# Held-back loads at the stage seams of a four-layer graph network, one DMA for the kept rows, a ring of 20 terms

## The chip, the cores and the metric

The kernel runs on one core of a Trainium2 chip (trn2). A core has five engines that run side by side: TensorE (PE in the profile), VectorE (DVE), ScalarE (ACT), GpSimd (POOL) and SyncE (SP), which here only issues DMAs. The metric is the device time of one execution in microseconds (us), median of several runs.

## The reference, cut to what matters

Four layers of a graph network on N = 10000 nodes and E = 5000 edges, all rows 512 floats wide. The edges come sorted by their destination `dst`. Each layer adds its output to x:

```python
h = relu(layernorm(x));  agg = segment_sum(h[src], dst, N)            # layer 0, GIN
x = x + (h + relu(bn(relu(bn((h + agg) @ W1 + b1)) @ W2 + b2)))
h = relu(layernorm(x));  x = x + gcn_conv(relu(gcn_conv(h, W1, b1)), W2, b2)   # layer 1
h = relu(layernorm(x))                                                 # layer 2, 64 paths
contrib = path_coeffs[None, :, None] * h[src].reshape(-1, 16, 32)[:, i1] * edge_attr.reshape(-1, 16, 32)[:, i2]
x = x + zeros(N, 512).at[dst].add(edge_out)      # edge_out[:, i3] += contrib
h = relu(layernorm(x))                                                 # layer 3
h_neigh = segment_mean(h[src] - edge_attr, dst) @ WO.T + segment_mean(h[dst] - edge_attr, src) @ WI.T + biases
x = x + prelu(concatenate((h @ WS.T + WS_b, h_neigh), 1) @ mlp_w.T + mlp_b)
```

## The kernel before, in words

**Stages.** The program is a row of stages, each a block of five instruction streams that ends with a barrier of all engines (`nc.Block`), after which the next stage begins: sort_edges (0 to 121 us in the trace), sum_segments "ginseg" (to 214), gin_up (to 710), gin_down and gin_out (to 1297), sum_segments "gcnseg" (to 1386), gcn (to 1682), sum_segments "gcnseg" again (to 1756), gcn (to 2050), path_products (to 2324), sum_messages (to 2668), last_layer (to 2956). Between two stages lies a seam: nothing of the next stage starts before the last engine and the last awaited DMA of the one before. There is no planner; every engine's order is written by hand, and each of SP, POOL and ACT has a queue of its own for the DMAs that it issues. An engine that waits holds everything behind it.

**Shapes.** The 5000 edges are 40 tiles of 128 rows (ET), in 10 groups of 4 tiles (EG, GT); the nodes are 20 groups of 4 tiles (NG), which are 1 MB each. `load_group` (L67) loads one group of x.

**sum_segments (L863 to L1000)** sums the source rows of the edges that share a node. Per group: POOL gathers four tiles (L889), DVE takes their statistics, ACT normalises, PE multiplies by a matrix of equal indices, ACT copies the four results out of PSUM into `out` (L955), SP stores. A node whose edges lie in two tiles needs their sums added across the cut: so SP copies the last row of each of the four tiles, which lie in partition 127, into the small tile `ends` (L996, one 2 KB DMA each, issued as soon as that tile is copied), and then stores the group, 1 MB, to the table `seg_a` (L997). After the tenth group PE multiplies the 40 kept rows by a 40 x 40 matrix (L989), ACT copies the result to `cut_sum`, and the stage ends when the last store has landed.

**gin_up (L1030) and gcn (L1742)** begin with `add_cut_rows` (L798): POOL scatters `cut_sum` onto `seg_a` by an indirect DMA (L800) and waits for its landing. Then, per group of four node tiles, it copies indices (L1094, L1790) and gathers the sums of the tiles (L1098, L1794) from `seg_a`; DVE adds them to the nodes' own rows (L1128, L1820), PE transposes and multiplies. At the same time SP loads the groups of x, up to the depth of its buffers, from the stage's first moment on. In the second gcn it also loads the rows of the residual (`gcn_res`).

**path_products (L1931)** works in 5 batches of 8 tiles. SP loads two small tables, the edge attributes of two batches (`load_attr`, L1976, 2 MB each) and two weights of 1 MB for the next stage (L1981). POOL gathers 40 tiles `path_h` (L1995), 256 KB each, without pause. DVE takes statistics, two groups per batch, makes scale and shift for each group in `norm_coefficients` (L779: six small instructions), ACT applies them (L2080). Then DVE makes 64 products per batch, one for each path (`path_term`, L2053, for all 8 tiles of the batch), into a ring of TERMS = 8 buffers, and PE adds them up in PSUM by two matmuls each (L2122), closes the sums (L2124), and after DVE and ACT have copied them (L2067) multiplies them by a matrix of equal nodes (L2130). POOL scatters the results onto x (L2001) and at the very end the cut rows (`add_cut_sum`, L838).

**sum_messages (L2142)** gathers rows of x at both ends of the edges (L2190), subtracts the attributes (`msg_attr`, L2344, three slots; L2231), sums, and scatters into `sides` (L2200). **last_layer (L2363)** begins with the last four tiles' scatters (L2426; the third waits for the first two to have landed) and the cut rows' (L2429), while SP loads x0 to x3; after all five have landed it loads side0 to side3. DVE adds x's product and side (L2482), ACT makes `last_h` (L2512), PE transposes it (L2554).

**Block end.** By default POOL drains at the end of a block; with `no_gpsimd_drain=True` it does not. Each stage also has `cleanup_on_exit`, which drains each engine and clears the stage's semaphores after the barrier (rows at L1934, L2142 in the trace); the change leaves that.

## Time and profile before

| | |
|---|---|
| median of 3 runs | 2962.17 us (2961.35 to 2964.70) |
| the profiled execution, its own time | 2958.03 us |
| its span, first to last instruction | 2955.9 us |
| mean granted TensorE clock | 0.918 of full |
| PE busy | 2506.4 us, 85% of the span |
| DVE busy | 1883.8 us, 64% |
| ACT busy | 1151.9 us, 39% |
| POOL busy | 988.5 us, 33% |
| moved by DMA | 669 MB, mean 226 GB/s |

How to read it: "busy" is time in which an engine ran an instruction; a wait is not busy. A share is an average over the stages with different limits. In rows, "A<-B" means out of B into A, "L12" the line, and in brackets stands the idle time of that engine before the instruction and what ended it. "POOLq" and "SPq" are the engines' sequencers, which issue DMAs. A granted clock of 1.00 is 2.4 GHz, of 0.50 1.2 GHz.

### The profile page before, as it was taken

The numbers are of one execution on the slowest core, as the hardware profiler recorded it, in microseconds if no ns is written. First come the engines' busy times: TensorE is split into PE (matmuls) and PEld (weight loads), VectorE is DVE, ScalarE is ACT, GpSimd is POOL, SyncE is SP. The second block draws the span as 40 slices with busy tenths as digits, with TensorE's granted clock in tenths as the row PEclk, the third lists the DMA queues.
The fourth block names the chain that finished last, engine by engine and source line by source line (L and its number), as shares of the span: only waits on it lengthen the run. The fifth ranks groups of instructions, "written<-read, shape, count | busy, mean of one in ns | idle before, by whom it ended". The sixth has DMA issues, their size and how long they took to land. (4 is left out here: it accounts for less than half of the span.)

```text
span 2955.9 us, 38326 instructions
## 1 busy us (share of the span) xinstructions
PE 2506.4 (85%) x11495; PEld 1968.5 (67%) x11495; DVE 1883.8 (64%) x4253; ACT 1151.9 (39%) x1921; POOL 988.5 (33%) x964
## 2 busy tenths in 40 slices
PE   6768999998999996444999749997799399996998
PEld 3327888887888886431777517785567288884887
DVE  7556666665645455344888507775887366655887
ACT  2264444444434333345455421111322244433554
POOL 0232111104754003133332243222522457652444
PEclk8779999999999998567999889998899699998999
DMA  3277666665989866987677397996634568766774
GB/s 122 95 268 250 218 218 224 217 227 184 339 320 393 300 222 251 413 298 279 219 232 229 130 333 270 306 312 235 206 71 76 137 145 182 166 107 209 243 246 160
DMA packets 272519, 669.02 MB, mean 226 GB/s; under 512 B 32924, under 2 KB 36195, under 8 KB 259174
## 3 DMA queue, kind: packets, MB, share of 16 engines
q1 hardware_dynamic: 165786, 366.12, 34.5%
q0 software_dynamic: 65792, 178.28, 23.5%
q10 hardware_dynamic: 40800, 122.89, 10.8%
q8 instruction: 70, 1.15, 0.1%
q14 instruction: 71, 0.58, 0.1%
HBM read 382.56 MB, written 284.39 MB: 226 GB/s over the span
## 5 line engine op out<-in xcount | busy, mean ns | idle before, releaser
L154 PE MATMUL gcn_rps<-gcn_wh,gcn_al 128*128 128x512 f32 x632 | 250.4, 396 | 10.6 <-DVE gcn_al L1825 10.6
L154 PE MATMUL up_yps<-up_ah,up_wl 128*128 128x512 f32 (+1 forms) x640 | 247.7, 387 | 1.4 <-DVE up_al L1138 1.4
L154 PE MATMUL down_ps<-down_zh,pool_low 128*128 128x512 f32 (+1 forms) x640 | 246.8, 386 | 2.2 <-DVE down_zl L1584 2.2
L155 PE MATMUL down_ps<-down_zl,pool_high 128*128 128x512 f32 (+1 forms) x640 | 246.6, 385 | 0.0
L156 PE MATMUL down_ps<-down_zh,pool_high 128*128 128x512 f32 (+1 forms) x640 | 246.4, 385 | 0.0
L156 PE MATMUL gcn_rps<-gcn_wh,gcn_ah 128*128 128x512 f32 x632 | 246.4, 390 | 0.0
L155 PE MATMUL gcn_rps<-gcn_wl,gcn_ah 128*128 128x512 f32 x632 | 246.2, 389 | 0.0
L156 PE MATMUL up_yps<-up_ah,up_wh 128*128 128x512 f32 (+1 forms) x640 | 246.0, 384 | 0.0
L155 PE MATMUL up_yps<-up_al,up_wh 128*128 128x512 f32 (+1 forms) x640 | 245.7, 384 | 0.0
L1875 ACT CAST gcn_ah<-gcn_tps 128x512 fp32r<-128x512 f32 x158 | 84.1, 596 | 287.5 <-PE gcn_tps L1908 287.2
L1577 DVE CAST down_zh<-pool_z 128x512 fp32r<-128x512 f32 (+1 forms) x160 | 70.5, 443 | 186.2 <-PE down_ps L156 176.7
L1794 POOL DMA_INDIRECT gcn_agg<-seg_a,gcn_index x158 | 150.7, 954 | 67.5 <-issue 36.0
L1143 DVE BATCH_NORM_STATS2 stats<-up_y 128x512 f32 (+2 forms) x160 | 102.9, 673 | 104.8 <-ACT up_y L1200 104.8
L2122 PE MATMUL path_total<-path_term,ident 128*128 128x256 f32 x640 | 146.6, 391 | 23.4 <-DVE path_term L2053 23.4
L2200 POOL DMA_INDIRECT sides<-means,node x76 | 124.0, 1631 | 93.8 <-DVE means L2246 54.7
L2437 POOL TENSOR_TENSOR means<-last_x,last_side 128x512 f32<-128x512 f32 x79 | 101.8, 1289 | 159.0 <-DVE last_side L2494 159.0
L2122 PEld LDWEIGHTS path_total<-path_term,ident 128*128 128x128 f32 x640 | 119.7, 194 | 50.9 <-issue 31.8
L2053 DVE SCALAR_TENSOR_TENSOR path_term<-path_h,path_coef,path_attr 128x256 f32 x320 | 135.1, 481 | 27.7 <-PE path_total L2122 14.0
L1200 ACT ACTIVATE up_y<-up_yps,up_bias 128x512 f32<-128x512 f32 (+1 forms) x160 | 102.2, 674 | 111.5 <-PE up_yps L156 109.5
L154 PEld LDWEIGHTS gcn_rps<-gcn_wh,gcn_al 128*128 128x128 f32 x632 | 118.8, 188 | 38.5 <-DVE gcn_al L1825 12.2
L1553 ACT ACTIVATE down_y<-down_ps,down_bias 128x512 f32<-128x512 f32 (+1 forms) x80 | 52.7, 679 | 232.9 <-PE down_ps L156 232.9
L1844 DVE SCALAR_TENSOR_TENSOR gcn_tmp<-gcn_rps,dis,gcn_bias 128x512 f32<-128x512 f32 x158 | 110.3, 743 | 46.2 <-PE gcn_rps L156 45.8
(412 smaller groups left out, 6346.7 us busy)
## 6 DMA issues: line engine op xcount, KB each, us to landing
y<-up_y ACTq DMA_DIRECT2D x38, 1024.0 KB, 4.1
pool_z<-y SPq DMA_DIRECT2D x19, 2048.0 KB, 11.3
sides<-down_const SPq DMA_DIRECT2D x20, 1024.0 KB, 13.0
seg_a<-gcnseg_out SPq DMA_DIRECT2D x20, 1024.0 KB, 6.0
up_x<-in_x SPq DMA_DIRECT2D x19, 1024.0 KB, 5.4
x<-up_x SPq DMA_DIRECT2D x19, 1024.0 KB, 4.4
y<-down_y ACTq DMA_DIRECT2D x19, 1024.0 KB, 5.4
pool_z<-y SPq DMA_DIRECT2D x19, 1024.0 KB
```

The costliest lines, as they stand in the source:

```text
L154: nc.tensor.matmul(out, wl, ah, start=first, stop=False)
L155: nc.tensor.matmul(out, wh, al, start=False, stop=False)
L156: return nc.tensor.matmul(out, wh, ah, start=False, stop=last)
L1143: nc.vector.bn_stats(stats[:, m, DS(g, 1), :].rearrange("p o s -> p (o s)"), y[:, m, 0:(TAIL if tail else GR)]).then_inc(measured, 1)
L1200: nc.scalar.activation(y[:, m, 0:cols], y_ps[m % 4][:, 0:cols], ACT.Identity, bias=bias[:, 0, m:m + 1]).then_inc(biased, 1)
L1794: nc.gpsimd.indirect_dma_start(out=agg[:, par, k, :], out_offset=None, in_=t.seg_in, in_offset=bass.IndirectOffsetOnAxis(ap=index[:, par, ...
L1844: nc.vector.scalar_tensor_tensor(tmp[:, k, :], row_ps[k][:], t.dis[:, DS(g * GT + k, 1)], bias[:], ALU.mult, ALU.add).then_inc(scaled, 1)
L1875: nc.scalar.copy(ah[:, par, k], turn_ps[k][:]).then_inc(halved, 1)
L2053: nc.vector.scalar_tensor_tensor(term[:, done % TERMS, :].rearrange("p (t k) -> p t k", k=EXT), h[:, first_col:first_col + BT, DS(one, EXT ...
L2122: nc.tensor.matmul(total[:, DS(segment * (BT * EXT), BT * EXT)], t.ident[:], term[:, done % TERMS, :], start=False, stop=False).then_inc(a ...
L2200: nc.gpsimd.indirect_dma_start(out=table, out_offset=bass.IndirectOffsetOnAxis(ap=t.node[q][:, first + k:first + k + 1], axis=0), in_=out[ ...
L2437: nc.gpsimd.tensor_tensor(out[:, par, k, :], x[:, slot, k, :], side[:, slot, k, :], ALU.add).then_inc(finished, 1)
```

## The change

Six edits, of which three stand in all seams of one kind.

A. In sum_segments the four 2 KB DMAs of a group's last rows become one DMA of 8 KB, issued after the fourth tile's copy.

B. `add_cut_rows` no longer waits. POOL waits for the landing after the first index copy and before the first gather. SP's load of the second group waits for it too, and in gcn the load of the third group also waits for the first group's four gathers.

C. In path_products, the first attribute load waits for the first 8 gathers, and the second and the two weights for all 40. TERMS goes from 8 to 20. Scale and shift of two groups are made in one pass for batches 2 to 4. `ids` is loaded ahead of `coef`.

D. path_products and sum_messages are blocks without POOL's drain. In sum_messages the first attribute load waits for the first group's four gathers, the second and third for the second group's.

E. last_layer's SP order is x0, x1, (two scatters landed) x2, (all five landed) side0, x3, side1 to side3.

```diff
 def add_cut_rows(nc, pl, t, landed):
...
-    pl.wait_ge(landed, 16)
+def norm_coefficients_pair(nc, v, norm, g):
+    y, half = (tile[:].rearrange("p a b -> p (a b)") for tile in (norm.scale, norm.half))
+    mean, var = (norm.mv[:].rearrange("p a b s -> p (a b) s")[:, :, s] for s in range(2))
+    v.wait_ge(norm.rooted, group_done(g + 1))
...
+    link(nc.vector.reciprocal(y, norm.root[:].rearrange("p a b -> p (a b)")))
+    finish_rsqrt(nc, link, y, half, var, LN_EPS)
+    nc.vector.scalar_tensor_tensor(norm.shift[:].rearrange("p a b -> p (a b)"), mean, -1.0, y, ALU.mult, ALU.mult).then_inc(norm.ready, 2)
+    v.sem_inc(norm.step, 5)
...
@@ sum_segments, SP @@
-                    for k in range(GT):
-                        sp.wait_ge(copied, tile_done(g, k))
-                        sp.dma_start(ends[g * GT + k:g * GT + k + 1, :], out[P - 1:P, par, k, :]).then_inc(kept[par], 16)
+                    sp.wait_ge(copied, tile_done(g, GT - 1))
+                    sp.dma_start(ends[g * GT:(g + 1) * GT, :], out[P - 1:P, par]).then_inc(kept[par], 16)
@@ gin_up, SP @@
+                    if isinstance(g, int) and g == 1:
+                        sp.wait_ge(cut_landed, 16)
@@ gin_up and gcn, POOL, between the index copy and the gathers @@
+                    if isinstance(g, int) and g == 0:
+                        pl.wait_ge(cut_landed, 16)
@@ gcn, SP @@
+                    if isinstance(g, int) and g == 1:
+                        sp.wait_ge(cut_landed, 16)
+                    if isinstance(g, int) and g == 2:
+                        sp.wait_ge(gathered[0], 64)
@@ path_products @@
-TERMS = 8
+TERMS = 20
-        with nc.Block() as block:
+        with nc.Block(no_gpsimd_drain=True) as block:
...
+                sp.wait_ge(gathered[1], GT * 16)
                 load_attr(0)
+                for g in range(2, EG):
+                    sp.wait_ge(gathered[g], GT * 16)
                 load_attr(1)
...
-                        for g in (2 * batch + 4, 2 * batch + 5):
-                            norm_coefficients(nc, v, norm, g, g % 2, GT)
+                        norm_coefficients_pair(nc, v, norm, 2 * batch + 4)
@@ sum_messages @@
-        with nc.Block() as block:
+        with nc.Block(no_gpsimd_drain=True) as block:
...
                 for i in range(SLOTS):
+                    sp.wait_ge(x_got[min(i, 1)], GT * 16)
                     load_attr(i)
@@ last_layer, SP @@
-                sp.wait_ge(summed, 16 * (GT + 1))
-                for j in range(4):
+                    if j == 1:
+                        sp.wait_ge(summed, 32)
+                    if j == 2:
+                        sp.wait_ge(summed, 16 * (GT + 1))
+                        load_side(0, 0, False)
+                for j in range(1, 4):
                     load_side(j, j, False)
```

Two places on SP. Semaphores are reused from stage to stage and stand under the name that they had in the first, so the name in brackets tells only that there is a wait, and whether it is another one. At the start of gcn, SP's instructions (L67 is the load of a group of x) before:

```order
L1770 UNCONDITIONAL_BRANCH [waits barrier_Pool_Activation_PE_DVE_SP_release]
L67 DMA gcn_x<-x 128x4x512
L1733 DMA gcn_bias<-in_L_gnn_b 128x512
L67 DMA gcn_x<-x 128x4x512
L67 DMA gcn_x<-x 128x4x512 [waits sort_tabled] x2
```

and in the change:

```order
L1790 UNCONDITIONAL_BRANCH [waits barrier_Pool_Activation_PE_DVE_SP_release]
L67 DMA gcn_x<-x 128x4x512
L1753 DMA gcn_bias<-in_L_gnn_b 128x512
L67 DMA gcn_x<-x 128x4x512 [waits sort_counted]
L67 DMA gcn_x<-x 128x4x512 [waits sort_tabled,sort_tied]
L67 DMA gcn_x<-x 128x4x512 [waits sort_tabled]
```

The order is the same; the second group now waits for the cut rows' landing, the third for the first group's gathers, and the fourth stands behind both.

At the start of last_layer, SP before:

```order
L67 DMA last_x<-x 128x4x512
L2403 DMA last_rest<-in_L_gnn_prelu_a 128x1
L67 DMA last_x<-x 128x4x512 x3
L67 DMA last_side<-sides 128x4x512 [waits sort_arranged]
L67 DMA last_side<-sides 128x4x512 x3
```

and in the change:

```order
L67 DMA last_x<-x 128x4x512
L2432 DMA last_rest<-in_L_gnn_prelu_a 128x1
L67 DMA last_x<-x 128x4x512
L67 DMA last_x<-x 128x4x512 [waits sort_arranged]
L67 DMA last_side<-sides 128x4x512 [waits sort_arranged]
L67 DMA last_x<-x 128x4x512
L67 DMA last_side<-sides 128x4x512 x3
```

Two of the four x loads have moved behind the scatters' waits, one of them behind the first side.

## Rows read from the trace of the kernel before

**Rows 1.** Windows: stretch, length; busy us (count) of PE, PEld, DVE, ACT, POOL; PE clock, DMA share, GB/s.

```profile
1398.00:1409.00 11.00, 0.00 (x0) 0.00 (x0) 0.51 (x1) 2.14 (x4) 7.82 (x9) 0.50 1.03 383
2317.00:2324.50 7.50, 0.00 (x0) 0.00 (x0) 0.00 (x0) 0.00 (x0) 0.00 (x0) 0.50 0.00 0
2664.60:2668.80 4.20, 0.00 (x0) 0.00 (x0) 0.00 (x0) 0.00 (x0) 0.00 (x0) 0.63 0.00 0
```

**Rows 2.** Timeline, seams into gcn: SP and PE at gcnseg's end (start us, us, ...).

```profile
1378.38 3.34 SPq L996 DMA_DIRECT2D gcnseg_ends<-gcnseg_out  x4
1381.77 0.58 SPq L997 DMA_DIRECT2D seg_a<-gcnseg_out  x1
...
1383.03 1.89 PE L989 MATMUL gcnseg_ps<-gcnseg_ends,cut_same 40*40 40x512 f32 x2 [6.55 <-DMA gcnseg_ends<-gcnseg_out]
```

**Rows 3.** Timeline of POOL: index copies after the cut scatter, in gin_up and both gcn.

```profile
221.53 0.64 POOL L1094 COPY up_index<-last 128x4 int32<-128x4 int32 x1 [3.57 <-DMA seg_a<-cut_sum,cut_dest]
...
1397.53 0.18 POOL L1790 COPY gcn_index<-last 128x4 int32<-128x4 int32 x1 [7.19 <-DMA seg_a<-cut_sum,cut_dest]
1398.56 1.03 POOL L1794 DMA_INDIRECT gcn_agg<-seg_a,gcn_index  x1 [0.85 <-POOL gcn_index L1790]
...
1767.60 0.18 POOL L1790 COPY gcn_index<-last 128x4 int32<-128x4 int32 x1 [7.79 <-DMA seg_a<-cut_sum,cut_dest]
```

**Rows 4.** Gathers' landings: L1794 in 1398 to 1403.5, then L889 in 124 to 131.

```profile
DMA to landing us min/median/max: 5.3/6.1/6.4
...
DMA to landing us min/median/max: 3.4/3.6/3.7
```

**Rows 5.** Timeline of DVE: first add in each gcn (in brackets the idle time before).

```profile
1408.49 2.50 DVE L1820 TENSOR_TENSOR gcn_agg<-gcn_agg,gcn_s 128x512 f32<-128x512 f32 x4 [11.31 <-DMA gcn_agg<-seg_a,gcn_index]
...
1777.81 2.50 DVE L1820 TENSOR_TENSOR gcn_agg<-gcn_agg,gcn_x 128x512 f32<-128x512 f32 x4 [17.02 <-DMA gcn_agg<-seg_a,gcn_index]
```

**Rows 6.** path_products' start: timeline of SP and DVE; landings of path_attr, 2050 to 2090.

```profile
2051.53 1.00 SPq L1976 DMA_DIRECT2D path_attr<-attr_sorted  x2
...
2062.86 2.47 DVE L756 BATCH_NORM_STATS2 pathn_stats<-path_h 128x6 f32<-128x512 f32 x4 [7.99 <-DMA path_h<-x,other]
...
2075.80 1.67 DVE L2053 SCALAR_TENSOR_TENSOR path_term<-path_h,path_coef,path_attr 128x256 f32 x4 [3.97 <-ACT path_h L2080]
...
DMA to landing us min/median/max: 13.3/19.7/26.0
```

**Rows 7.** L1995's gathers, 2051 to 2102: duration ns, first and last start.

```profile
L1995 POOL DMA_INDIRECT path_h<-x,other x40: 942/946/1008, 2051.5 to 2100.4; - x40
```

**Rows 8.** Page, costliest groups: the path stage's matmuls and products (busy us, mean ns | idle).

```profile
L2122 PE MATMUL path_total<-path_term,ident 128*128 128x256 f32 x640 | 146.6, 391 | 23.4 <-DVE path_term L2053 23.4
...
L2053 DVE SCALAR_TENSOR_TENSOR path_term<-path_h,path_coef,path_attr 128x256 f32 x320 | 135.1, 481 | 27.7 <-PE path_total L2122 14.0
```

**Rows 9.** Timeline of DVE after the second batch: second group's reciprocal of the pair.

```profile
2169.47 0.18 DVE L789 RECIPROCAL pathn_scale<-pathn_root 128x4 f32<-128x4 f32 x1 [2.95 <-ACT pathn_root L774]
```

**Rows 10.** Timeline of POOL at the path stage's end; of DVE at the messages' start.

```profile
2313.50 1.46 POOL L838 DMA_INDIRECT x<-path_cut_ends,cut_node  x1 [4.18 <-DMA x<-path_h,node]
2325.34 1.87 POOL L2190 DMA_INDIRECT msg_x<-x,other  x1 [10.38 <-POOLq L1934]
...
2343.73 2.73 DVE L2231 TENSOR_TENSOR msg_z<-msg_z,msg_attr 128x512 f32<-128x512 f32 x4 [0.96 <-ACT msg_z L2273]
```

**Rows 11.** The chain that ended last, at the start of last_layer (start us, us, what).

```profile
2672.44 9.58 DMA sides<-means,node
...
2684.14 5.08 DMA sides<-means,node
...
2689.51 3.39 DMA sides<-cut_means,cut_node
2692.91 5.50 DMA last_side<-sides
...
2700.59 1.11 PE last_tps L2554 x4
```

More of the change, by code:

```diff
@@ L801, in add_cut_rows, with link @@
                                  in_=t.cut_sum[:], in_offset=None, compute_op=ALU.add).then_inc(landed, 16)
-    pl.wait_ge(landed, 16)
+def norm_coefficients_pair(nc, v, norm, g):
+    y, half = (tile[:].rearrange("p a b -> p (a b)") for tile in (norm.scale, norm.half))
+    mean, var = (norm.mv[:].rearrange("p a b s -> p (a b) s")[:, :, s] for s in range(2))
+    v.wait_ge(norm.rooted, group_done(g + 1))
+    n = [0]
+    def link(ins):
+        n[0] += 1
+        ins.then_inc(norm.step, 1)
+        v.wait_ge(norm.step, g * 5 + n[0])
+    link(nc.vector.reciprocal(y, norm.root[:].rearrange("p a b -> p (a b)")))
+    finish_rsqrt(nc, link, y, half, var, LN_EPS)
+    nc.vector.scalar_tensor_tensor(norm.shift[:].rearrange("p a b -> p (a b)"), mean, -1.0, y, ALU.mult, ALU.mult).then_inc(norm.ready, 2)
+    v.sem_inc(norm.step, 5)
 def make_cut_sum(nc, ctx, q, ends, name, psum):
@@ L951, in body @@
                     wait_uses(a, stored[par], 16 * i)
-                    wait_uses(a, kept[par], 16 * GT * i)
+                    wait_uses(a, kept[par], 16 * i)
                     for k in range(GT):
@@ L984, in _ @@
                 for par in range(2):
-                    pe.wait_ge(kept[par], 16 * GT * (EG // 2))
+                    pe.wait_ge(kept[par], 16 * (EG // 2))
                 pe.wait_ge(copied, tile_done(EG - 1, GT - 1))
@@ L1792, in fetch @@
                     pl.sem_inc(sent, 1)
+                    if isinstance(g, int) and g == 0:
+                        pl.wait_ge(cut_landed, 16)
                     for k in range(tiles):
@@ L1965, in o_bank @@
             return o[:, 2 * n:2 * n + 2].rearrange("p s t k -> p (s t k)")
-        with nc.Block() as block:
+        with nc.Block(no_gpsimd_drain=True) as block:
             @block.sync
             def _(sp):
+                sp.dma_start(ids[:].rearrange("o a b -> o (a b)"), paths.rearrange("(o a) b -> o (a b)", o=1)).then_inc(consts, 16)
                 sp.dma_start(coef[:], coeffs.rearrange("(o d) -> o d", o=1).to_broadcast([P, PATHS])).then_inc(consts, 16)
-                sp.dma_start(ids[:].rearrange("o a b -> o (a b)"), paths.rearrange("(o a) b -> o (a b)", o=1)).then_inc(consts, 16)
                 def load_attr(batch):
```

## The prediction

> **What bounds the kernel now.** I read the page first and then, stage by stage, the timelines around the seams, because the change touches almost nothing within a stage except in path_products. PE is busy 85% of the span, but at a seam nothing hides anything: the cut rows, the first index copy, the first gathers and the first add come one after the other. Into the first gcn, POOL's first index copy starts at 1397.53 after 7.19 us of waiting for the scattered cut rows, the first gather at 1398.56 [rows 3], and DVE's first add at 1408.49 after 11.31 idle [rows 5]; PE does nothing for all of 1398 to 1409 while the DMA engines are full at 383 GB/s [rows 1]. So the transfers that the first result needs share the engines with loads of x that nobody needs yet. The seam into gin_up has the same chain, with 3.57 us for the cut rows in place of 7.19, and the one into the second gcn has 7.79 [rows 3]. At the two later seams the DMA engines are silent: nothing runs anywhere in 2317.0 to 2324.5 and in 2664.6 to 2668.8 [rows 1]. The last layer's chain is made of transfers alone up to 2698: 9.58, 5.08, 3.39 and 5.50 us [rows 11].
>
> The sum below is made against the profiled execution, 2958.0 us, and moved at the end to the median of the runs, which lies 4.1 us higher.
>
> **A, one DMA for four kept rows (three uses).** The last group's four DMAs take 3.34 us on SP, and the 1 MB store is issued behind them, at 1381.77 [rows 2]. One such DMA is a quarter, 0.84 us, so the store can come at most 2.5 us earlier; the first of the four was issued before ACT had copied the last tile, and the new one waits for that copy, so less than all of it is won. Bounds 0.5 and 2.5 a seam; I take 1.5, near the middle. PE's cut matmul moves with it, since it starts 1.3 us behind the end of the fourth issue [rows 2], and so both candidates for the stage's end move. Inside a stage the earlier store frees `out` sooner; in the second gcnseg I give that 1.0 in all, between 0 and 2. Three seams: -4.5, and -1.0.
>
> **B, the wait for the cut rows moved behind the index copy, and loads held.** What leaves the chain is the copy and the gap after it: 1398.56 - 1397.53 = 1.0 in gcn, and 0.64 + 0.85 = 1.5 in gin_up, whose copy starts at 221.53 and is longer [rows 3]. Nothing is queued behind POOL's wait but the gathers that need it anyway. Behind SP's wait stand all later loads of x.
> Into the first gcn, the cut rows' landing took 7.19 with three loads of x issued beside it, and 3.57 into gin_up [rows 3], where SP issues the second load of x only behind four small tables, so that one load stands beside the scatter. With one load left I take the lower: -3.6, bounds 0 and -4. The first four gathers landed in 5.3 to 6.4 us beside the loads of x and in 3.4 to 3.7 where nothing else ran [rows 4]; the held loads leave them alone, -2.1, bounds 0 and -2.5. What is late next is the second group of x: it arrives after the first group's sums, but a gcn stage spends some 15 us on a group (295 us for 20), so its load has that long, and I cost it at 0.
> Into the second gcn, two loads (x and the residual) are still issued ahead of the wait, so I take less of the 7.79 [rows 3]: -4.0 for cut rows, copy and gathers together, bounds -2 and -7.
> Gin_up -1.5; first gcn -1.0 - 3.6 - 2.1 = -6.7; second gcn -4.0.
>
> A page bears on the gathers. The Trainium skill's "DMA: Bandwidth & Descriptors", section "Anatomy of one DMA — SWDGE (gpsimd) path", gives a transfer from that queue a fixed 2.0 us and then its bytes at 436 GB/s: 2.6 us for the 256 KB of one gather. The rows have 3.4 to 3.7 for it with nothing beside it [rows 4], so the trace does not agree; by the page each gcn seam would give 0.8 us or so more, and the sum would end some 1.6 us lower.
>
> **C, path_products.** *First attributes held.* The gathers start every 1.25 us (40 of them from 2051.5 to 2100.4 [rows 7]), so the eighth starts at 2060.3 and, by the 3.7 us of [rows 4], has landed at 2064.0. The first attribute load took 13.3 us beside the same gathers, the second, behind it, 26.0 [rows 6]. 2064.0 + 13.3 + 0.9 for its issue (0.5, half of the 1.00 for two) and the wake-up is 2078.2, where the products now start at 2075.80 [rows 6]: **+2.4**. In 2065 to 2078 nothing else than the gathers competes; they move 256 KB in 1.25 us, 210 GB/s, of the 383 [rows 1], which leaves 173 for 2 MB: 12 us. The lower bound is that products start when `path_h` is ready, earlier than now because the gathers land sooner (the stats' 7.99 idle [rows 6]): -3.3. The upper bound is +9, if it takes 19.7 us, the middle of 13.3 and 26.0.
> *Second attributes and weights held until 40 gathers.* They are issued near 2104 and land within 26 us; the second batch's products start near 2128. Costed at nothing, and that cover is what the slower rival doubts.
> *Ring of 20.* PE waited 23.4 us for products in all, 18 of it before the first one; DVE waited 14.0 for PE [rows 8]. Products and matmul pairs go at nearly the same pace, so a deeper ring gives only what PE loses while DVE takes statistics between products: at most 23.4 - 18 = 5.4, at least 0. I take -3.1, most of it in the first batch.
> *Pair.* 18 small DVE instructions of 0.16 to 0.18 us [rows 9] go, 3 us in all, but the second group's reciprocal had waited 2.95 us for ACT's root [rows 9], and the first group's work ran inside that wait. 0; bounds -1.5 and +1.
> Sum of C without the drain: -0.7.
>
> **D, messages.** *No drain.* Nothing runs for 7.5 us in the one seam and 4.2 in the other [rows 1], and POOL stands 10.38 us between the last scatter and the first gather [rows 10]. The stage's cleanup, which stays, drains POOL too, right after the barrier. Whatever POOL waits for, it will then wait for there. I take -0.3 a seam; bounds 0 and -7.5, and 0 and -4.2.
> *Attributes held.* The first gathers have the engines to themselves; the first subtraction at 2343.73 [rows 10] needs both. The load now starts at some 2338 and needs 6 or so: it can be late by 1. I take 0; bounds -1.2 and +3.
>
> **E, last_layer.** Two 1 MB loads fewer run beside the two first scatters, whose landing took 9.58 us, where the next one took 5.08 and the cut rows' 3.39 [rows 11]. I take -2.5 of the 9.58 to 5.08 that could go, bounds 0 and -5. x2 and x3 come later; side0 has x2 ahead of it in its queue, issued some 8 us before. PE's first transpose at 2700.59 [rows 11] follows side0.
>
> **Sum.** A -5.5, B -12.2, C -0.7, D -0.6, E -2.5: **-21.5**. 2958.0 - 21.5 = 2936.5; at the median 2940.7.
>
> **The rivals.**
> *The drains really vanish.* If nothing in the cleanup takes them over, the two silent stretches go but for 1 us each of barrier: (7.5 - 1) + (4.2 - 1) = 9.7 more, **2931**. For it: no DMA moves in them [rows 1], so they wait for no data. Against: the cleanup's own drain. 0.27.
> *Scatters and gathers are as slow by themselves.* If 7.19, 7.79 and 9.58 are the cost of many small read-and-add packets after a pause, not of sharing, B gives only the copies, 1.5 + 1.0 + 1.0, and E nothing: A -5.5, B -3.5, C -0.7, D -0.6 = -10.3, **2951.9**. For it: 9.58 against 5.08 for the same form of scatter in one stage [rows 11]. Against: 3.57 against 7.19 and 3.5 against 6 for the same form elsewhere [rows 3, 4]. 0.15.
> *Slower: the held attribute load starves.* If 2 MB issued in the midst of a stream of gathers gets no share until the stream ends, it lands at 2101.4 + 3 and some 5 of its own, and the first products start near 2109 in place of 2075.8: +33 for the +2.4 of the sum, 2940.7 + 30.8 = **2971**. It decides as soon as that load takes over 13.3 + 21.5 = 35 us. For it: the second load needed 26.0. Against: the first needed 13.3 beside the same stream [rows 6]. 0.05.
> Here the Trainium skill speaks against the change: "Trainium Kernel Development and Optimization", section "Best Practices", tells one to overlap DMA with compute by double buffers, and C gives up a load that was early. By this rule holding it could only cost, and the row's 13.3 us bears it out to the extent of the +2.4.
> *It nets to nothing,* by late groups of x at several seams or by one part undoing another: 2957 to 2966. 0.05.
>
> **How the numbers follow.** The forecast has 0.48. Its own bounds, taken together and not all at one end, are some 8 us to each side, 2933 to 2949. For 8 in 10 the drains' case must be in with half of its own spread, 2925, and the second rival with a little of its own, 2955. Some 0.2% is what a measurement of this kernel can tell from no change, here 5.9 us. Slower than 2968: the third rival and little else, 0.05. Within: 0.08. Faster: 0.87.
>
> **What would show it.** In the profile of the changed kernel: one kept-rows DMA per group on SP; idle before gcn's first add down from 11.31 to 8 or less; the cut rows' landing near 4 us; the first path product at 2078 less what was won before; POOL's wait before the first `msg_x` still near 10 us (if 3, the drains' rival is right); the first pair of last scatters under 8 us; side0 before 2695 less what was won before. I am wrong if the first attributes take over 20 us, if DVE waits on x after its first group in gcn or last_layer, or if the seams' landings have not moved.

## The result and the profile after

| | before | changed |
|---|---|---|
| median | 2962.99 us (2959.78 to 2968.47, 8 runs) | 2945.22 us (2940.04 to 2953.45, 8 runs) |
| ratio to before | | 0.994, 95% interval 0.9925 to 0.9955 |
| profiled execution | 2958.03, span 2955.9 | 2946.86, span 2945.1 |

The change gains 17.8 us by the medians, where 21.5 were forecast, and 2945.22 lies in the range. The sum came near by luck: several of its terms were far off and cancelled. With the drains put back (e1 below) the rest of the change gives 8.5 us, where 20.9 were forecast for it.

The two profiled executions differ by 11 us only. The one of before was 5 us under its median, and most of the missing 6.7 us lies in one place where the code is the same: from the second gcn's first transposes to path_products' first matmul it took 2055.02 - 1778.60 = 276.4 us, the changed kernel 282.2, while the kernel before with nothing but its drains removed (below) took 282.6, and seven profiles of the change and its variants 277.3 to 289.1. So I compare stretches around each seam, not times from the start.

POOL at the seams of the changed kernel, from its timeline (start us, us, instruction, in brackets the idle time before and what ended it), which answers to [rows 3]:

```profile
221.72 1.17 POOL L1118 DMA_INDIRECT pool_agg<-seg_a,up_index  x1 [1.90 <-DMA seg_a<-cut_sum,cut_dest]
...
1390.05 1.50 POOL L1814 COPY gcn_index<-last 128x4 int32<-128x4 int32 x1
1394.11 1.03 POOL L1820 DMA_INDIRECT gcn_agg<-seg_a,gcn_index  x1 [2.56 <-DMA seg_a<-cut_sum,cut_dest]
...
1756.62 1.02 POOL L1820 DMA_INDIRECT gcn_agg<-seg_a,gcn_index  x1 [4.93 <-DMA seg_a<-cut_sum,cut_dest]
```

The index copy now stands beside the landing. In the first gcn the gather starts 1394.11 - 1388.14 = 6.0 us after the scatter's start, where it was 1398.56 - 1387.94 = 10.6. In the second it starts 8.2 after it, where it was 11.0. DVE's first add follows the first gather's start by 8.0 us in the first gcn, where it was 9.9, but by 10.6 in the second, where it was 9.2.

DVE's first add in both, which answers to [rows 5]:

```profile
1402.10 2.54 DVE L1846 TENSOR_TENSOR gcn_agg<-gcn_agg,gcn_s 128x512 f32<-128x512 f32 x4 [4.62 <-DMA gcn_agg<-seg_a,gcn_index]
...
1767.24 2.50 DVE L1846 TENSOR_TENSOR gcn_agg<-gcn_agg,gcn_x 128x512 f32<-128x512 f32 x4 [15.60 <-DMA gcn_agg<-seg_a,gcn_index]
```

11.31 of idle became 4.62 in the first gcn; in the second, 17.02 became only 15.60. The start of path_products, which answers to [rows 6], timelines of SP and DVE:

```profile
2058.61 41.30 SPq L2002 DMA_DIRECT2D path_attr<-attr_sorted  x2
...
2053.46 2.47 DVE L756 BATCH_NORM_STATS2 pathn_stats<-path_h 128x6 f32<-128x512 f32 x4 [3.40 <-DMA path_h<-x,other]
...
2073.98 1.67 DVE L2082 SCALAR_TENSOR_TENSOR path_term<-path_h,path_coef,path_attr 128x256 f32 x4 [10.84 <-issue]
```

The gathers land sooner (3.40 of idle before the statistics, 7.99 before), but the products then stand 10.84 us, until the first attributes are there, some 15 us after their issue. The row counts both loads as one group, hence its 41.30: the second was issued at its end, after all 40 gathers.

The two seams without POOL's drain, timelines of POOL and DVE, which answer to [rows 10]:

```profile
2310.82 1.46 POOL L855 DMA_INDIRECT x<-path_cut_ends,cut_node  x1 [4.44 <-DMA x<-path_h,node]
2316.27 1.90 POOL L2218 DMA_INDIRECT msg_x<-x,other  x1 [3.99 <-POOLq L1960]
...
2659.74 2.51 POOL L2459 DMA_INDIRECT sides<-means,node  x1 [6.86 <-POOLq L2170]
...
2327.79 2.47 DVE L756 BATCH_NORM_STATS2 msgn_stats<-msg_x 128x6 f32<-128x512 f32 x4 [4.72 <-DMA msg_x<-x,other]
...
2336.80 2.50 DVE L2259 TENSOR_TENSOR msg_z<-msg_z,msg_attr 128x512 f32<-128x512 f32 x4 [4.48 <-DMA msg_attr<-attr_sorted]
```

POOL's 10.38 us between scatter and first gather are 3.99 now, and 10.44 before the last layer's first scatter are 6.86: 6.4 and 3.6 us are gone. The first subtraction now waits 4.48 us for the held attributes; it used to wait 0.96, and for ACT.

The last layer's chain, which answers to [rows 11]:

```profile
2662.55 8.76 DMA sides<-means,node
...
2673.43 6.30 DMA sides<-means,node
...
2680.03 3.50 DMA sides<-cut_means,cut_node
...
2683.54 5.34 DMA last_side<-sides
```

8.76 + 6.30 + 3.50 + 5.34 = 23.9 us, where it was 9.58 + 5.08 + 3.39 + 5.50 = 23.6. Nothing was won here.

**By stretch.** Each is the time between two first matmuls on PE, so a shift before it doesn't count (it is the same at both ends). "As before" are the kernel before and e2; "changed" the five profiles in which the stretch has the changed code (the changed kernel, e1, e3, e5, e7 for the gcn seams); e1 to e11 are the experiments below, by the first part of their names.

| stretch on PE | as before | changed | one part undone |
|---|---|---|---|
| ginseg's first matmul to gin_up's first transpose | 108.8, 109.5 | 105.1 to 108.6, mean of seven 106.7 | |
| first gcnseg's first matmul to first gcn's transpose | 97.7, 97.1 | 89.3 to 89.6 | loads free 96.0; four small DMAs 90.9 |
| second gcnseg's first matmul to second gcn's transpose | 87.5, 87.8 | 82.3 to 83.1 | loads free 82.2; four small DMAs 87.2 |
| path_products' first matmul to first product's matmul | 21.5, 21.3 | 22.9 to 26.0, mean of six 24.6 | attributes free 21.3 |
| path_products' last matmul to messages' first transpose | 34.3 | 29.6 to 31.7 | attributes free 28.8; drains back 38.2 |
| messages' last matmul to last layer's first transpose | 18.1 | 14.3 to 14.6 | drains back 17.8 |

### The profile page after: what moved, and what is told of

Read it like the earlier page. It is cut to its first block and busy times, and to the rows that moved or that the text cites. A ratio compares the mean times of both kernels' runs of the same rounds, so it can differ in the third digit from the quotient of the medians.

```text
span 2945.1 us, 38233 instructions
## 1 busy us (share of the span) xinstructions
PE 2513.2 (85%) x11495; PEld 1974.3 (67%) x11495; DVE 1878.6 (64%) x4235; ACT 1152.7 (39%) x1921; POOL 994.1 (34%) x964
## 5 line engine op out<-in xcount | busy, mean ns | idle before, releaser
L154 PE MATMUL gcn_rps<-gcn_wh,gcn_al 128*128 128x512 f32 x632 | 251.6, 398 | 10.7 <-DVE gcn_al L1851 10.5
L2150 PEld LDWEIGHTS path_total<-path_term,ident 128*128 128x128 f32 x640 | 120.1, 194 | 52.6 <-issue 34.2
```

The costliest lines, as they stand in the source:

```text
L154: nc.tensor.matmul(out, wl, ah, start=first, stop=False)
L2150: nc.tensor.matmul(total[:, DS(segment * (BT * EXT), BT * EXT)], t.ident[:], term[:, done % TERMS, :], start=False, stop=False).then_inc(a ...
```

## Experiments

Eleven kernels, each in five rounds beside the kernel before; ratios are to it. The changed kernel's is 0.994 (0.9925 to 0.9955).

**e1, the drains back.** The changed kernel with

```diff
-        with nc.Block(no_gpsimd_drain=True) as block:
+        with nc.Block() as block:
```

in both stages. Expected:

> The changed kernel with POOL's drain restored in both blocks. Theory 1, the drains were 10 us of their own and went with the change (POOL's idle before the first message gather 3.99 us in the changed kernel, 10.38 before; before the first scatter of the last layer 6.86 and 10.44): about 10 us slower than the changed kernel, ratio to the kernel before near 0.9975, POOL's idle back at 10.4 at both places. Theory 2, my forecast, the cleanup's drain takes over what the block's drain had: 0.6 us slower, ratio 0.994, and the shorter idle comes from something else, such as less data in flight.

Measured 2954.89 us, ratio 0.9969 (0.9957 to 0.9981), 9.7 us over the changed kernel's median; by the two ratios it is 8.6 us, and their intervals lie apart. The waits of POOL in its profile (us in total, times, longest):

```profile
POOL msg_x L2218 <- POOLq L1960: 10.3, 1, 10.3
POOL sides L2459 <- POOLq L2170: 10.2, 1, 10.2
```

**e2, only the drains removed,** in the kernel before:

```diff
-        with nc.Block() as block:
+        with nc.Block(no_gpsimd_drain=True) as block:
```

Expected:

> The kernel before with the two blocks without drain and nothing else. Theory 1: both idle times fall to 4 and 7 us, and the whole gains 10 us, ratio 0.9966, since here the message attributes are loaded at once. Theory 2: ratio 0.9998. If the drains are only worth it together with the held loads, it lies between.

Measured 2951.36 us, ratio 0.9958 (0.9942 to 0.9974). The same waits:

```profile
POOL sides L2426 <- POOLq L2142: 6.7, 1, 6.7
POOL msg_x L2190 <- POOLq L1934: 3.9, 1, 3.9
```

Both ways the drains are worth 9 to 12 us, alone or with the rest, and the idle times follow the edit to 0.3 us. Theory 1 holds and my term of 0.6 falls: the cleanup's drain, left in place, did not take the time over.

**e3, attributes free.** Expected:

> The changed kernel with the first attribute load of path_products and all three of sum_messages issued at once; the second path load and the weights stay held. Theory 1, in both stages the held attributes are what the first products wait for (10.8 us of idle before the first path product, 4.5 before the first subtraction): the first product comes 4 to 7 us earlier in its stage, the first subtraction 2.5 to 3.5 earlier, together 7 to 10 us, ratio near 0.991. Theory 2, the gathers then share again with the attributes and lose what the attributes win: within 2 us of the changed kernel, 0.994.

```diff
-                sp.wait_ge(gathered[1], GT * 16)
                 load_attr(0)
...
                 for i in range(SLOTS):
-                    sp.wait_ge(x_got[min(i, 1)], GT * 16)
                     load_attr(i)
```

Measured 2941.1 us, ratio 0.9922 (0.9906 to 0.9939). Its timeline of DVE, path stage and then messages:

```profile
2062.20 2.47 DVE L756 BATCH_NORM_STATS2 pathn_stats<-path_h 128x6 f32<-128x512 f32 x4 [7.77 <-DMA path_h<-x,other]
...
2075.17 1.67 DVE L2081 SCALAR_TENSOR_TENSOR path_term<-path_h,path_coef,path_attr 128x256 f32 x4 [3.97 <-ACT path_h L2107]
...
2331.23 2.47 DVE L756 BATCH_NORM_STATS2 msgn_stats<-msg_x 128x6 f32<-128x512 f32 x4 [6.23 <-DMA msg_x<-x,other]
...
2336.72 2.73 DVE L2258 TENSOR_TENSOR msg_z<-msg_z,msg_attr 128x512 f32<-128x512 f32 x4 [0.96 <-ACT msg_z L2300]
```

The gathers take their time back (7.77, as before), and the products no longer wait for attributes but for ACT. Net, the first product comes 3.3 us earlier in its stage (21.3 against 24.6), and the first subtraction follows the first message gather by 18.5 us in place of 20.5. That is some 5 of the 7 to 10 us that theory 1 asked for. The medians say 4.1, but the ratios' intervals overlap, so it is the stretches that show it.

**e4, gcn's loads free.** Expected:

> The changed kernel without the two waits of SP in gcn; POOL's wait stays behind the index copy. Theory 1, sharing was what made the landings long, and holding loads gives later in the second gcn what it won at its seam: the cut rows' landing goes back to about 7 us in both, the first add comes 5 us later in the first gcn and 4 in the second, but the second gcn's later waits for x become shorter, so it loses 5 in the first and nearly nothing in the second: ratio 0.996. Theory 2, scatters and gathers are as slow by themselves: nothing moves, 0.994.

```diff
                 def load(g, par, i, slot, lap, tail):
-                    if isinstance(g, int) and g == 1:
-                        sp.wait_ge(cut_landed, 16)
-                    if isinstance(g, int) and g == 2:
-                        sp.wait_ge(gathered[0], 64)
```

Measured 2949.5 us, ratio 0.995 (0.9935 to 0.9965). POOL and DVE at the first gcn's start:

```profile
1394.64 1.03 POOL L1816 DMA_INDIRECT gcn_agg<-seg_a,gcn_index  x1 [6.25 <-DMA seg_a<-cut_sum,cut_dest]
...
1405.30 2.50 DVE L1842 TENSOR_TENSOR gcn_agg<-gcn_agg,gcn_s 128x512 f32<-128x512 f32 x4 [10.95 <-DMA gcn_agg<-seg_a,gcn_index]
```

POOL waits 6.25 in place of 2.56 us for the cut rows, and from the first gather's start to the add it takes 10.7 in place of 8.0 us (the 10.95 and 4.62 in DVE's brackets hold parts of both): sharing was the cause, and the holds give the first gcn 6.5 us (96.0 against 89.5). The medians differ by 4.3 and the intervals of the ratios overlap, so here too it is the stretch that shows it.

In the second gcn the holds give nothing: 82.2 us without them, 82.3 to 83.1 with them. POOL's wait for the cut rows is 4.88 us without and 4.93 with them, and from the first gather's start to the add it takes 10.6 us in both. Two things can explain it. The first residual load is still issued beside the scatter; e8 tests this. And the hold ends when the cut rows have landed, which is when the gathers start, so that the second group's loads of x and of the residual, 1 MB each, then run beside these; no run tests that by itself. SP's loads in the changed kernel, whose gathers start at 1756.62 to 1760.44:

```profile
1756.37 0.37 SPq L67 DMA_DIRECT2D gcn_x<-r  x1
1756.78 0.51 SPq L67 DMA_DIRECT2D gcn_res<-x  x1
```

So theory 1 holds for the first seam; at the second the cut rows' landing did not go back to 7 us, and the later waits for x did not become shorter, so the net result was as it said, but by another way. Why the wait behind the scatter's end is 5.9 us there even without holds, where it was 7.79 before and 6.8 in e2, isn't shown. DVE's waits for x in the second gcn, in the kernel before, in e2 and in e4:

```profile
DVE gcn_agg L1820 <- DMA gcn_x<-r: 18.8, 11, 3.5
```

```profile
DVE gcn_agg L1820 <- DMA gcn_x<-r: 22.4, 9, 4.1
```

```profile
DVE gcn_agg L1842 <- DMA gcn_x<-r: 23.1, 10, 3.4
```

The first two have the same code and differ by 3.6 us (the changed kernel, with the holds, has 20.6). A giving back of that size can't be read from single profiles of this stage.

**e5, a ring of 8** in the changed kernel:

```diff
-TERMS = 20
+TERMS = 8
```

Expected:

> The changed kernel with the ring of products back at 8 terms; the pass for two groups stays. Read from the first batch's first product matmul to the second batch's: 53.6 us before, 52.3 in all profiles with the change. Theory 1, the ring gave this: back at 53.6 and the later batches 0.3 to 0.5 longer each, together 2 to 3 us slower. Theory 2, the pair gave it or nothing holds DVE back but the matmuls: 52.3 stays, no difference.

Measured 2942.1 us, ratio 0.9939 (0.9922 to 0.9955): no difference. The stretch of the first batch was 54.6, but 52.2 to 53.8 in the others up to e7, with the ring of 20; so it was asked again (e10).

**e6, four small DMAs of kept rows.** Expected:

> The changed kernel with four 2 KB DMAs of kept rows per group again. Theory 1 (my term, some 1.5 us a seam and 1 in the second gcnseg): 5.5 us slower in all. Theory 2, as the profiles without held gcn loads suggest (first gcn's seam 1.4 us shorter than before, of which 1.0 is the index copy; second gcn's 5.4 us shorter, of which 1.0 is the copy): next to nothing in the first two seams and 4 us from the second gcnseg's start to the second gcn's first transposes.

```diff
-                    sp.wait_ge(copied, tile_done(g, GT - 1))
-                    sp.dma_start(ends[g * GT:(g + 1) * GT, :], out[P - 1:P, par]).then_inc(kept[par], 16)
+                    for k in range(GT):
+                        sp.wait_ge(copied, tile_done(g, k))
+                        sp.dma_start(ends[g * GT + k:g * GT + k + 1, :], out[P - 1:P, par, k, :]).then_inc(kept[par], 16)
```

(with the waits on `kept` scaled back). Measured 2948.24 us, ratio 0.9955 (0.9942 to 0.9969). SP at the second gcnseg's end, in e6 and then in the changed kernel:

```profile
1739.94 2.39 SPq L1013 DMA_DIRECT2D gcnseg_ends<-gcnseg_out  x4
1742.38 0.58 SPq L1014 DMA_DIRECT2D seg_a<-gcnseg_out  x1
1743.00 3.35 SPq L1013 DMA_DIRECT2D gcnseg_ends<-gcnseg_out  x4
1746.39 0.58 SPq L1014 DMA_DIRECT2D seg_a<-gcnseg_out  x1
1751.76 0.39 SPq L67 DMA_DIRECT2D gcn_x<-r  x1
```

```profile
1738.84 0.59 SPq L1012 DMA_DIRECT2D gcnseg_ends<-gcnseg_out  x1
1739.47 0.45 SPq L1013 DMA_DIRECT2D seg_a<-gcnseg_out  x1
1741.39 0.59 SPq L1012 DMA_DIRECT2D gcnseg_ends<-gcnseg_out  x1
1742.03 0.57 SPq L1013 DMA_DIRECT2D seg_a<-gcnseg_out  x1
1747.67 0.38 SPq L67 DMA_DIRECT2D gcn_x<-r  x1
```

With small DMAs the last store is issued at 1746.39 behind a backlog, 4.4 us later than with one, and the next stage starts 4.1 later. This is more than one group's backlog. The store stands 2.4 us behind ACT's last copy, which ends at 1743.95, and 0.7 us behind it with one DMA, where it ends at 1741.36; that makes 1.8. The other 2.6 is that the last copies themselves come later, since ACT waits for earlier stores to free `out`. By stretch one DMA is worth 87.2 - 82.8 = 4.4 us in the second gcnseg, 90.9 - 89.5 = 1.4 in the first, and nothing that can be seen in ginseg (106.75 with four, mean 106.7). The medians differ by 3.0 and the ratios' intervals overlap; the 4.4 rests on one profile with four DMAs, in a stretch that varies by 0.8 us over the five with one. Theory 2 was right except for the first gcnseg, where there is a little.

**e7, the last layer's loads in the old order.**

```diff
-                    if j == 1:
-                        sp.wait_ge(summed, 32)
-                    if j == 2:
-                        sp.wait_ge(summed, 16 * (GT + 1))
-                        load_side(0, 0, False)
-                for j in range(1, 4):
+                sp.wait_ge(summed, 16 * (GT + 1))
+                for j in range(4):
                     load_side(j, j, False)
```

Expected:

> The changed kernel with the last layer's loads in the old order, four x at once and the sides after all scatters. The forecast had 2.5 us for the new order: by it the chain from the first scatter to the first side's landing gets 2.5 us longer. The rival, that the scatters are as slow by themselves: in the profile of the changed kernel this chain is 0.35 us longer than before in place of shorter, so no difference within 1 us.

Measured 2936.51 us, ratio 0.9925 (0.991 to 0.994). The chain:

```profile
2650.77 10.03 DMA sides<-means,node
...
2662.92 5.28 DMA sides<-means,node
...
2668.49 3.47 DMA sides<-cut_means,cut_node
...
2671.98 5.31 DMA last_side<-sides
```

24.1 us against 23.9: the first pair of scatters gets 1.3 faster by the new order, and the second pair, beside which x2 now runs, 1.0 slower. So the chain shows nothing for the order. The median is 8.7 us under the changed kernel's, 4.4 by the ratios, whose intervals overlap; nothing in the chain accounts for it, and e9 against e8, the same edit once more, shows no such gain.

**e8, a mend.** Expected:

> A mend of the change: in path_products the first attribute load waits for the first four gathers (not eight), in sum_messages nothing is held, in the second gcn the first residual load waits for the cut rows' landing. Theory 1, a transfer that two things share is worth holding only as long as the other is late: the first path product comes 22 to 24 us after the stage's first matmul less what it is now (24.5 with eight held, 21.3 with none held): 20; the messages' seam 28.8 as with none held (31.7 now); the second gcn's seam 2 us shorter than 82.9 since its cut rows, 4.9 us late now, have one load less beside them. Together 7 to 9 us faster than the changed kernel, ratio to the kernel before 0.991. Theory 2, the DMA engines are full anyway in these stretches and each shift only moves the wait: within 3 us of the changed kernel.

```diff
-                sp.wait_ge(gathered[1], GT * 16)
+                sp.wait_ge(gathered[0], GT * 16)
                 load_attr(0)
+                sp.wait_ge(gathered[1], GT * 16)
...
-                    sp.wait_ge(x_got[min(i, 1)], GT * 16)
...
                     if residual is not None:
+                        if isinstance(g, int) and g == 0:
+                            sp.wait_ge(cut_landed, 16)
```

Measured 2932.49 us (2931.53 to 2936.96), ratio 0.9909 (0.9895 to 0.9924): the fastest so far, 12.7 us under the changed kernel's median and 9.2 by the ratios, since the kernel before was itself 2.5 us faster beside it (2960.5 against 2963.0). POOL in the second gcn:

```profile
1750.24 1.02 POOL L1822 DMA_INDIRECT gcn_agg<-seg_a,gcn_index  x1 [2.58 <-DMA seg_a<-cut_sum,cut_dest]
```

2.58 in place of 4.93: the residual load was what shared with the scatter there. Of these 2.35 us 1.0 is lost again behind it: the residual's first load now runs beside the gathers too, and the first add comes 11.7 us after the first gather's start, where it was 10.6. The seam is 81.9 us, and 80.3 to 81.4 in the three kernels that follow, against 82.8. The first product came at 21.1, not at 20, so holding for four gathers is no better than for none; the messages' seam is 29.5, as with free attributes. The terms that I can name (second gcn, path, messages) make 1.5 + 3.5 + 1.8 = 6.8 us. Theory 1 had 4.5, 2.9 and 2 for the path, the messages and the gcn, so each gave less than expected, and 2.4 of the 9.2 are not accounted for; the two ratios' intervals just miss each other.

**e9, the mend with the old order in the last layer** (e8 with e7's diff). Expected:

> The mended kernel with the last layer's loads in the old order. If the order of these loads is worth nothing, as the chain's 24.1 us in the old order against 23.9 in the new says: the same as the mended kernel, ratio 0.991 within 0.001. If it won what I forecast: 2.5 us slower.

Measured 2933.99 us, ratio 0.9914 (0.9897 to 0.9931): the same, as e7 said.

**e10, the mend with a ring of 8** (e8 with e5's diff). Expected:

> The mended kernel with a ring of 8. The stretch from the first batch's first product matmul to the second batch's is 53.6 us with 20 terms in that profile. Theory 1, the ring is worth 1 to 2 us a first batch and less later (54.6 with 8 terms, 52.2 to 53.8 with 20, in the profiles so far): 54.6 to 55 and 2 us slower in all. Theory 2, it is worth nothing: within 0.5 us in this stretch and 1 us from there to the stage's last matmul (179.7).

Measured 2935.56 us, ratio 0.9913 (0.9895 to 0.993): the same. From the first product's matmul to the last's, PE took 211.9 us in the kernel before and 213.3 and 209.3 with 8 terms (e5, e10), and 209.9, 212.0, 211.7 and 211.3 with 20 (the changed kernel, e8, e9, e11). DVE's waits for PE in the stage, e10 and then e8:

```profile
DVE path_term L2085 <- PE path_total L2153: 12.2, 12, 8.5
```

```profile
DVE path_term L2085 <- PE path_total L2153: 7.8, 13, 3.5
```

The ring takes 4.4 us of DVE's waits before products away, and they come back before the copies of the sums, e10 and then e8:

```profile
DVE path_o L2099 <- PE path_total L2155: 4.8, 2, 2.4
```

```profile
DVE path_o L2099 <- PE path_total L2155: 9.4, 2, 7.0
```

Together they are 17.0 and 17.2 us: DVE runs further ahead of PE and then waits for it at the batch's end. None of PE's work ends sooner, nor does the first batch: its stretch is 52.6 us here with 8 terms and 52.2 to 54.2 in all profiles with 20. Theory 2.

**e11, the mend with scale and shift group by group:**

```diff
-                        norm_coefficients_pair(nc, v, norm, 2 * batch + 4)
+                        for g in (2 * batch + 4, 2 * batch + 5):
+                            norm_coefficients(nc, v, norm, g, g % 2, GT)
```

Expected:

> The mended kernel with scale and shift made group by group. Forecast and its mechanism: the second group's reciprocal waits for ACT's root in either case, so no difference within 1 us, and DVE's reciprocal of the second group shows 2 to 3.5 us of idle ahead of it. The rival, the 18 instructions and their chain are on the path: 3 us slower, 1 in each of three batches.

Measured 2933.34 us, ratio 0.9908 (0.9892 to 0.9925): the same. The second group's reciprocal in e11, and the pair's in the changed kernel:

```profile
2153.66 0.18 DVE L789 RECIPROCAL pathn_scale<-pathn_root 128x4 f32<-128x4 f32 x1 [3.12 <-ACT pathn_root L774]
```

```profile
2122.77 0.20 DVE L816 RECIPROCAL pathn_scale<-pathn_root 128x8 f32<-128x8 f32 x1 [3.42 <-ACT pathn_root L774]
```

Both wait over 3 us for ACT's root, as [rows 9] had it.

## Why the prediction was right, and where it was not

The forecast's time held by luck, with terms that missed to both sides:

| term | forecast | by the stretches |
|---|---|---|
| A and B at gin_up | -3.0 | -2.4 |
| A and B at the first gcn | -8.2 | -7.9 |
| A and B at the second gcn | -6.5 | -4.9 |
| first path attributes held | +2.4 | +3.2 |
| ring of 20 | -3.1 | 0 |
| pair | 0 | 0 |
| drain before the messages, and their attributes held | -0.3 | -3.4 (-5.1 and +1.8) |
| drain before the last layer | -0.3 | -3.7 |
| order of the last loads | -2.5 | 0 |
| sum | -21.5 | -19.1 |

The stretches' sum is 1.3 us from the medians' 17.8. The ring, the last loads, the second gcn, gin_up, the first attributes and the first gcn gave 8.9 us less than forecast, the two seams with the drains 6.5 more. The gin_up row is the least sure: its stretch varies by 3.5 us over the profiles of the change.

- **The first gcn** went as worked out in its main part, the sharing: the wait behind the scatter's issue, which starts at 1388.14 and takes 2.39, fell from 7.19 to 1394.11 - 1390.53 = 3.6 us, the index copy stands beside it, and DVE's add starts 3.2 us after the fourth gather's issue, 5.2 before. The estimate of 2.6 us for 256 KB, from the Trainium skill's figures for a transfer from this queue ("DMA: Bandwidth & Descriptors", "Anatomy of one DMA — SWDGE (gpsimd) path"), was not reached here either. The first five gathers' landings are 3.7 to 5.5 us, with the second group's load of x, issued at 1393.86, beside them. The parts differ from the forecast's: the holds gave 6.5 us (e4) where they had 5.7, A 1.4 (e6) where it had 1.5, and the moved index copy next to nothing where it had 1.0, for in e4 the first add comes 20.3 us after the scatter's start and before it came 20.6 after it. e4 excludes the rival that scatters and gathers are as slow by themselves.
- **The second gcn.** The step that failed is "two loads are still issued ahead of the wait, so I take less": the cut rows, copy and gathers were costed at -4.0, and the holds gave nothing (e4). What came came from A, 4.4 us where I had 1.5 and 1.0 (e6): the 1.5 at the seam was near right (1.8), and the 1.0 for earlier stores inside the stage was the mis-sized term (2.6). The 3.34 us for four [rows 2] was in front of me; for the inside I took the middle of a bound, where the rows of this stage's own SP queue and ACT's waits for stores could have been read. The profiles of the kernel before and of the changed one, set side by side, make the split less sharp: the last store is 3.4 us earlier in the stage than in the kernel before, and the way from the scatter's start to the add 1.4 shorter.
- **The drains.** The step "whatever POOL waits for, it will then wait for there" was wrong. It was a guess about a mechanism that no row showed, and the row that spoke on it, 7.5 and 4.2 us in which nothing moves [rows 1], spoke for the other case. The rival with 0.27 had mechanism and size right (9.7 more; by the medians 9.7 in e1 and 12.0 in e2). Had the forecast's step been right, the change would have measured as e1 did, 2954.89 us, 14 over the forecast and at the very end of the stated range.
- **The message attributes.** Costed at 0 with an upper bound of +3. From the first message gather to the first subtraction it takes 20.6 us in e1 and 20.5 in the changed kernel, 18.4 in the kernel before and 18.5 in e3, so the hold costs 2.1 to 2.2 with drains and without. (The stretch on PE has 38.2 - 34.3 = 3.9 for e1, but 1.7 of it lies ahead of the first gather.) The 6 us that I gave the load is near the 5.34 of the last layer's first side, also 1 MB; but this one runs beside the second group's gathers, and the subtraction came 9.0 us after its issue.
- **The ring.** The term of -3.1 took PE's 5.4 us of waiting as the bound and went above half of it. Neither the first batch nor the whole stage became shorter by it (e10): the wait for PE only moved from DVE's products to its copies of the sums.
- **The last layer.** Holding two loads speeds up what runs first and slows what runs next, 1.3 against 1.0 us. The term counted the one only.
- **The signs.** Those of the first gcn showed (4.62 us of idle in place of 11.31, the cut rows at 3.6). POOL's wait before the messages, named as near 10 us, is 3.99, which by the prediction's own words makes the drains' rival right; the first pair of last scatters took 8.76 us, not under 8. DVE does wait for x after its first group in the second gcn, 20.6 us, but the kernel before does so for 18.8 and e2 for 22.4, so this sign could tell nothing.
- **The slower rival** (the held load starves) was excluded: the first attributes took some 15 us, not 35. In small, though, the Trainium skill's advice to overlap DMA with compute ("Trainium Kernel Development and Optimization", "Best Practices") was right at these two loads: both holds cost time, 3.2 and 1.8 us.

## What to carry to other kernels

At a seam, ask what the first result needs and let only that move: in the first gcn the gain was the excess of the landings (3.6 us for a scatter and 2 for the gathers). But the load held must not itself be needed within its own loaded landing time, or it only changes places with what it made room for. Count what still shares: with one 1 MB load of x beside the scatter POOL waited 2.6 us for it (first gcn, and the second in e8), with a load of x and one of the residual 4.9, the same as with none held. And look at when a hold ends, for what it lets go then runs beside the next transfers of the chain. Silent stretches, with no DMA and no engine busy, are the cheapest to ask about: here they were about half of the gain. A single profile of a stage limited by transfers can differ by 6 us for the same code, so compare short stretches over several profiles before explaining a difference.

## What was not expected of the hardware

At these two seams, where POOL's last work was indirect scatters, its drain at the block's end cost time of its own, 6.4 us at one and 3.6 at the other, beyond the scatters' landing: in [rows 1] no DMA moves in these stretches. The drain of the cleanup stayed and did not take this time over (e2: 3.9 and 6.7 us of idle in place of 10.4 and 10.4). Why the two differ stays open; no run tells it, and none takes the drain from a block whose last POOL work is something else.

Four DMAs of 2 KB in a row held SP's queue for 3.35 us, one of 8 KB for 0.59, at the same seam (e6 and the changed kernel). The bytes are the same, so it is the number of issues that delays the 1 MB store behind them.
